# The fifth product of each hidden block of an expert tile on 64 partitions, two blocks side by side, and one PSUM bank per block

## The chip, the core and the metric

One NeuronCore of a Trainium2 chip runs the whole program in one launch. The metric is the device time in microseconds, lower is better. The kernel before takes 467.79 us (median of 3 runs, 466.98 to 468.55).

## The reference

The input is x[8, 192, 16, 16] in float32. Three layers follow each other: a small convolutional attention along rows, a linear attention with 12 heads over 192 channels, and a mixture of 8 experts of which every token takes its best 2. Only the last one is touched by the change:

```python
combine = jnp.sum(topk_gates[:, :, None] * jax.nn.one_hot(topk_idx, E, dtype=x.dtype), axis=1)
out = jnp.zeros_like(x_flat)
for e in range(E):
    h = jax.nn.gelu(x_flat @ w1[e] + b1[e], approximate=False)
    y = h @ w2[e] + b2[e]
    out = out + combine[:, e:e + 1] * y
```

There are 2048 tokens, D = 192 channels, F = 768 hidden channels and E = 8 experts.

## The kernel before

Everything is written by hand for five engines, with semaphores between them. The first half (both attentions, the layer norms, the gate and the routing) lasts to about 260 us of the profiled execution. In it, GpSimd splits the expert weights into a high and a low part, each representable in the matmul's reduced float type. `split_up(e)` (L646 to L659) does it for the first layer: `hi` and `lo` for channels 0 to 127, and `far` for channels 128 to 191, whose high part stands on partitions 0 to 63 and whose low part on partitions 64 to 127 (the subtraction at L658 writes the lower half of the partitions only). The sync engine stores each expert's result in HBM and loads the next raw weights (L566 to L570). The same GpSimd queue then goes on to `split_down` and to the layer norm's small steps (L709, L715, L727).

The second half is the expert loop. The routing has sorted the tokens' slots by expert into NT = 23 tiles of 256 slots. For each tile j:

- SP loads the expert's split first-layer weights into `u_ring` (L601, three slots), when ScalarE has finished the GELUs of tile j - 3 (L597).
- GpSimd gathers the tile's rows from HBM into `rows_in` (L742, three slots), up to three tiles ahead.
- TensorE turns the rows (`turn_rows`, L1440 and L1441, into bank 4); ScalarE casts them to `gz_hi` (L869) and VectorE makes the rest `gz_lo` (L1145). Chunk 0 holds channels 0 to 127. Chunk 1 holds channels 128 to 191 twice, on partitions 0 to 63 and again on 64 to 127.
- `hidden(j)` (L1445 to L1456) makes six blocks of 128 hidden channels, five products each: `u_hi` x `hi[0]`, `u_hi` x `lo[0]`, `u_lo` x `hi[0]`, `u_far` x `hi[1]`, `u_far` x `lo[1]`. All five use 128 partitions and 256 columns. Two blocks share one of four PSUM banks, so eight blocks fit; `h_filled` counts the blocks, and the GELU of either block waits for both (L874).
- ScalarE applies the GELU to each block twice, L882 to `h_hi` and L883 to `h_f`; VectorE makes `h_lo` (L1163).
- `project(j)` (L1458 to L1471) is 24 products into banks 5 and 6.
- ScalarE and VectorE scale the result into `y_out` (L892, L1171), four halves deep; GpSimd adds each half to the accumulator in HBM with an indirect DMA (`add_rows`, L753). The first half of a tile waits until both adds of the tile before have landed (L752).

TensorE's order is `hidden(j)`, `turn_rows(j+1)`, `project(j-1)`. ScalarE's order is six GELU pairs, `split_rows(j+1)`, `half_out(j-1)`. GpSimd's is `gather_rows(j+3)`, `add_rows(j-2)`. After the loop SP waits for all adds (L615), the sum is loaded, turned and stored.

Of the kernel before, what the change touches and what calls it, by code (L numbers as in the profile page):

```python
# [7 lines left out]
F32R = mybir.dt.float32r  # L8
# [3 lines left out]
ALU = mybir.AluOpType  # L12
# [3 lines left out]
P = 128  # L16
# [4 lines left out]
CB = C - P  # L21
# [12 lines left out]
E, F = 8, 768  # L34
KT = F // P
# [3 lines left out]
SLOTS = 256  # L39
# [7 lines left out]
U_SLOTS = 3  # L47
# [15 lines left out]
RING = 7  # L63
Z_RING = 3
LOADS = ((0, 1), (1, 2), (2, 4), (4, 6), (6, 8))
LAST_WARM = 14


def schedule():
# [98 lines left out]
def conv_attn_moe_kernel(nc, x_rows, x_tok, w_qkv0, wc_t, gamma, w_kqv, b_kq, b_v, w_feat, proj_t, proj_b, gate_w,  # L168
# [8 lines left out]
    with ExitStack() as ctx:  # L177
# [15 lines left out]
        bank = [ctx.enter_context(nc.psum_tensor(f"bank{i}", [P, 512], F32)) for i in range(8)]  # L193
# [69 lines left out]
        first = Region(own.at, end_at)  # L263
# [63 lines left out]
        u_ring = [ring.tile(f"u_ring{k}", [UROW], F32R) for k in range(U_SLOTS)]  # L327
# [97 lines left out]
        u_part = sem("u_part")  # L425
# [8 lines left out]
        h_filled = sem("h_filled")  # L434
        gelu_done = sem("gelu_done")
# [61 lines left out]
        def wait_pos(eng, s, value):  # L497

            if not isinstance(value, int) or value > 0:
                eng.wait_ge(s, value)  # L500
# [10 lines left out]
        def token_rows_of(table, u, cols):  # L511
            return table[u * 2 * P:(u + 1) * 2 * P, cols].rearrange("(k p) c -> p k c", p=P)

        block = ctx.enter_context(nc.Block())


        @block.sync
        def _(sp):
# [13 lines left out]
            for part, lo, hi in ((slice(0, P), 0, 0), (slice(0, CB), 1, 0), (slice(CB, P), 1, 0)):  # L532
                src = w_kqv[0:P] if lo == 0 else w_kqv[P:C]
# [28 lines left out]
            for k in range(2):  # L562
                rows = slice(T + k * P, T + (k + 1) * P)
                sp.dma_start(z_dram[rows], blank[:, 0:ROW]).then_inc(pads_stored, 16)
                sp.dma_start(acc_dram[rows], blank[:, 0:C]).then_inc(pads_stored, 16)
            for e in range(E):  # L566
                sp.wait_ge(u_part, 4 * (e + 1))
                sp.dma_start(u_dram[e * P:(e + 1) * P], u_split[e % 2][:]).then_inc(u_stored[e % 2], 16)
                if e + 2 < E:
                    load_w1(e + 2)  # L570

            for u in range(BATCH):
                m = BATCH + u
# [54 lines left out]
        def _(pool):  # L628
# [17 lines left out]
            def split_up(e):  # L646

                raw, to = w1_raw[e % 2], u_split[e % 2]
                pool.wait_ge(ld_w1[e % 2], 32 * (e // 2 + 1))
                if e >= 2:  # L650
                    pool.wait_ge(u_stored[e % 2], 16 * (e // 2))
                hi, lo, far = to[:, 0:F], to[:, F:2 * F], to[:, 2 * F:3 * F]
                nc.gpsimd.tensor_copy(hi.bitcast(F32R), raw[:, 0:F]).then_inc(u_part, 1)
                nc.gpsimd.tensor_copy(far.bitcast(F32R), raw[:, F:2 * F]).then_inc(u_part, 1)
                pool.wait_ge(u_part, 4 * e + 1)
                nc.gpsimd.tensor_tensor(lo.bitcast(F32R), raw[:, 0:F], hi, ALU.subtract).then_inc(u_part, 1)
                pool.wait_ge(u_part, 4 * e + 3)
                nc.gpsimd.tensor_tensor(far[CB:P].bitcast(F32R), raw[CB:P, F:2 * F], far[CB:P], ALU.subtract).then_inc(u_part, 1)  # L658
                pool.wait_ge(u_part, 4 * e + 4)  # L659

            def load_w2(n):

# [41 lines left out]
            for step, i in order:  # L704
                if step == "stats":
                    ln, u = i
                    m = ln * BATCH + u
# [65 lines left out]
        def _(act):  # L773
            for step, i in order:
# [33 lines left out]
                elif step == "z" and i[0] == 1:  # L808

                    u = i[1]  # L810
                    m = BATCH + u
# [3 lines left out]
                    mm = m - Z_RING  # L815
                    act.wait_ge(filled, JOB["zT", (mm // BATCH, mm % BATCH), 0] + 1)
                    for k in range(2):
                        t = 2 * u + k
# [33 lines left out]
                elif step == "route":  # L852
                    lo, hi = GROUPS[i]
# [17 lines left out]

            def gelu_tile(j, m):

                act.wait_ge(h_filled, KT * j + 2 * (m // 2) + 2)  # L874
                if m == 0 and j >= 2:
                    act.wait_ge(out_filled, 2 * (j - 1))
                if m % 2 == 0:
                    wait_pos(act, h_done, 3 * j + m // 2 - 2)
                q = 3 * j + m // 2
                src = bank[q % 4][:, (m % 2) * SLOTS:(m % 2 + 1) * SLOTS]  # L880
                bias = u_ring[j % U_SLOTS][:, 3 * F + m:3 * F + m + 1].bitcast(F32)
                nc.scalar.activation(h_hi[j % 2][:, m], src, ACT.Gelu, bias=bias)  # L882
                nc.scalar.activation(h_f[:, q % 3, m % 2], src, ACT.Gelu, bias=bias).then_inc(gelu_done, 1)  # L883
# [306 lines left out]
        def _(pe):  # L1190
            mm = nc.tensor.matmul

            def split_sum(dst, terms):

                for k, (a, b) in enumerate(terms):
                    ins = mm(dst, a, b, start=(k == 0), stop=(k == len(terms) - 1))  # L1196
                return ins
# [11 lines left out]
            for step, i in order:  # L1209
# [34 lines left out]
                elif step == "attn":  # L1244
# [7 lines left out]
                    for t in range(LT):  # L1252
                        ins = mm(attn_bank[rows, 0:L], v_t[:, t, WW * i:WW * i + 32], beta_t[:, i % 2, t], start=(t == 0),  # L1253
                                 stop=(t == LT - 1))
# [190 lines left out]
            def hidden(j):  # L1445

                pe.wait_ge(u_landed[j % U_SLOTS], 16 * (j // U_SLOTS + 1))
                pe.wait_ge(gz_lo_done, j + 1)
                hi, lo = ([g[j % 2][:, c].rearrange("p k t -> p (k t)") for c in range(2)] for g in (gz_hi, gz_lo))
                for m in range(KT):  # L1450
                    q = 3 * j + m // 2
                    if m % 2 == 0:
                        wait_pos(pe, gelu_done, 2 * (q - 3))
                    u_hi, u_lo, u_far = (u_ring[j % U_SLOTS][:, part * F + m * P:part * F + (m + 1) * P] for part in range(3))
                    split_sum(bank[q % 4][:, (m % 2) * SLOTS:(m % 2 + 1) * SLOTS],
                              ((u_hi, hi[0]), (u_hi, lo[0]), (u_lo, hi[0]), (u_far, hi[1]), (u_far, lo[1]))).then_inc(h_filled, 1)  # L1456

            def project(j):  # L1458

# [118 lines left out]
```

## Time and profile before

| | |
|---|---|
| median of the runs | 467.79 us |
| the profiled execution | 471.74 us |
| its span, first to last instruction | 469.9 us |
| TensorE's mean granted clock in it | 0.855 of full |
| share of the span: TensorE matmuls | 86% |
| VectorE / ScalarE / GpSimd | 52% / 45% / 49% |

The profiled execution is some 4 us longer than the median; 2 us of that lie outside its span. Times in the rows are microseconds from the first instruction. "Busy" for TensorE is time in which a matmul record is open, and matmuls overlap in the pipe, so the distance between starts tells more than the length of one.

### The profile page before, as it was taken

The page shows a single profiled execution, that of the slowest core. Times are in us where ns is not written, and L with a number is a line of the kernel's source. Part 1 is how long each engine was busy: PE and PEld are TensorE (multiplying, and loading weights), DVE is VectorE, ACT ScalarE, POOL GpSimd, SP SyncE. Part 2 cuts the span into 40 slices and gives each one's busy share as a digit, 9 for nine tenths or more (in the row PEclk, how much of TensorE's full clock was granted, in tenths as well). Part 3 has the DMA queues.
Part 4 walks back from the last instruction along what each step waited for, and adds up shares of the span by engine and source line. Part 5 has one row for each costly group of instructions (what it writes and reads, how often), then busy time and mean ns, then how long its engine had stood idle before and what let it go on. Part 6 is the DMA issues. An engine that isn't in the chain of part 4 may idle for free.

```text
span 469.9 us, 7118 instructions
## 1 busy us (share of the span) xinstructions
PE 402.0 (86%) x2379; PEld 330.3 (70%) x2379; DVE 243.9 (52%) x620; ACT 209.4 (45%) x523; POOL 231.4 (49%) x222
## 2 busy tenths in 40 slices
PE   8987987899999999557333679999999999999965
PEld 5753444587787667435321579999999999999935
DVE  0248887886451354554679535455454544545302
ACT  1024444434433232111200177878777787877502
POOL 0267879723800174233300645576777767665430
PEclk8559999989999985555555599999999999999996
DMA  7999986100110033011103695777778787783347
GB/s 150 256 308 314 329 294 253 51 1 0 52 52 0 0 96 95 24 54 43 26 0 105 211 326 175 246 219 206 238 197 249 207 233 227 204 247 39 33 65 231
DMA packets 35948, 71.16 MB, mean 151 GB/s; under 512 B 10288, under 2 KB 27272, under 8 KB 31944
## 3 DMA queue, kind: packets, MB, share of 16 engines
q1 hardware_dynamic: 25064, 55.36, 35.9%
q0 software_dynamic: 9696, 14.28, 14.4%
q10 hardware_dynamic: 1152, 1.05, 0.7%
q8 instruction: 20, 0.33, 0.3%
q14 instruction: 16, 0.13, 0.1%
HBM read 50.92 MB, written 19.76 MB: 150 GB/s over the span
## 4 chain that ended last, share of the span: by engine, by line
PE 47%; DVE 15%; DMA 14%; issue 5%; POOL 5%; ACT 2%; SPq 0%; POOLq 0%; DVEq 0%; ACTq 0%
PE bank L1196 16%; DMA acc_dram<-y_out,token_rows 12%; PE bank L1469 5%; POOL acc_dram L753 4%; DVE scores_e L971 3%; PE bank L1368 3%; PE bank L1470 3%; PE bank L1367 2%; PE bank L1339 2%; DVE in_block L1110 2%; DVE in_lane L1108 1%; PE bank L1253 1%; PE bank L1348 1%; PE bank L1349 1%; DMA t_tok<-acc_dram 1%
## 5 line engine op out<-in xcount | busy, mean ns | idle before, releaser
L753 POOL DMA_INDIRECT acc_dram<-y_out,token_rows x46 | 74.4, 1618 | 44.9 <-DMA acc_dram<-y_out,token_rows 35.3
L1163 DVE TENSOR_TENSOR h_lo<-h_f,h_hi 128x512 fp32r<-128x512 f32 x69 | 47.9, 694 | 82.4 <-ACT h_f L883 82.4
L1196 PE MATMUL bank<-gz_hi,u_ring 128*128 128x256 f32 x414 | 85.4, 287 | 4.4 <-DVE gz_lo L1145 4.4
L1469 PE MATMUL bank<-d_all,h_hi 128*128 x276 | 82.1, 364 | 0.0
L882 ACT ACTIVATE h_hi<-bank,u_ring 128x256 fp32r<-128x256 f32 x138 | 69.5, 504 | 21.3 <-PE bank L1196 21.3
L742 POOL DMA_INDIRECT rows_in<-z_dram,token_rows x46 | 46.6, 1012 | 55.8 <-DVE token_rows L1136 32.9
L1196 PE MATMUL bank<-gz_lo,u_ring 128*128 128x256 f32 x276 | 73.8, 285 | 0.0
L1196 PEld LDWEIGHTS bank<-gz_hi,u_ring 128*128 128x128 f32 x414 | 69.7, 192 | 5.0 <-issue 5.0
L883 ACT ACTIVATE h_f<-bank,u_ring 128x256 f32<-128x256 f32 x138 | 70.3, 510 | 0.0
L1470 PE MATMUL bank<-d_all,h_lo 128*128 x276 | 69.3, 251 | 0.0
L1196 PEld LDWEIGHTS bank<-gz_lo,u_ring 128*128 128x128 f32 x276 | 53.1, 192 | 0.0
L1470 PEld LDWEIGHTS bank<-d_all,h_lo 128*128 128x128 f32 x276 | 52.7, 191 | 0.0
L1469 PEld LDWEIGHTS bank<-d_all,h_hi 128*128 128x128 f32 x276 | 51.8, 188 | 0.2 <-issue 0.2
L709 POOL TENSOR_SCALAR var_eps<-mean_var 128x2 f32<-128x2 f32 x16 | 3.8, 238 | 75.1 <-DVE mean_var L985 74.9
L892 ACT ACTIVATE y_out<-bank,gate_of 128x192 f32<-128x192 f32 x46 | 21.7, 472 | 23.9 <-PE bank L1470 23.9
L1196 PE MATMUL bank<-gate_hl,z_hi 128*128 128x16 f32 x32 | 9.9, 351 | 23.6 <-DVE z_hi L1003 23.3
L971 DVE TENSOR_SCALAR scores_e<-scores_e,row_rec 128x384 f32<-128x384 f32 x24 | 27.1, 1183 | 0.3
L1196 PEld LDWEIGHTS bank<-gate_hl,z_hi 128*128 128x128 f32 x32 | 8.8, 307 | 25.0 <-DVE z_hi L1003 24.4
L1171 DVE SCALAR_TENSOR_TENSOR y_out<-bank,gate_of,y_out 128x192 f32<-128x192 f32 x46 | 19.0, 414 | 9.3 <-ACT y_out L892 9.3
L790 ACT ACTIVATE scores_e<-bank,neg_max 128x384 f32<-128x384 f32 x24 | 13.7, 578 | 20.6 <-issue 11.7
L824 ACT CAST z_hi<-bank 128x512 fp32r<-128x512 f32 x16 | 9.3, 586 | 30.5 <-PE bank L1285 30.3
L851 ACT COPY y_t<-bank 128x512 f32<-128x512 f32 x8 | 4.7, 586 | 34.5 <-PE bank L1357 34.5
(201 smaller groups left out, 836.4 us busy)
## 6 DMA issues: line engine op xcount, KB each, us to landing
u_ring<-u_dram SPq DMA_DIRECT2D x23, 1155.0 KB, 5.4
u_dram<-u_split SPq DMA_DIRECT2D x8, 1155.0 KB, 5.3
w_raw<-in_w_dram SPq DMA_DIRECT2D x8, 768.0 KB, 6.6
w_raw<-in_w_dram POOLq DMA_DIRECT2D x6, 576.0 KB, 4.2
t_tok<-in_x_tok_dram SPq DMA_DIRECT2D x1, 1536.0 KB, 8.7
z_dram<-z_tok SPq DMA_DIRECT2D x8, 192.0 KB, 2.0
acc_dram<-t_tok SPq DMA_DIRECT2D x8, 192.0 KB, 3.7
w_raw<-in_w_dram SPq DMA_DIRECT2D x2, 576.0 KB, 8.1
```

The lines of the kernel that those rows point to most:

```text
L742: nc.gpsimd.indirect_dma_start(rows_in[slot][:, k], None, z_dram, bass.IndirectOffsetOnAxis(ap=token_rows[:, h:h + 1], axis=0)).then_inc(r ...
L753: nc.gpsimd.indirect_dma_start(acc_dram, bass.IndirectOffsetOnAxis(ap=token_rows[:, h:h + 1], axis=0), y_out[:, h % 4], None, compute_op=A ...
L882: nc.scalar.activation(h_hi[j % 2][:, m], src, ACT.Gelu, bias=bias)
L883: nc.scalar.activation(h_f[:, q % 3, m % 2], src, ACT.Gelu, bias=bias).then_inc(gelu_done, 1)
L892: nc.scalar.activation(y_out[:, h % 4], bank[5 + k][:, 0:C], ACT.Copy, scale=gate_of[:, h % 8:h % 8 + 1]).then_inc(y_half, 1)
L971: nc.vector.tensor_scalar(e, e, row_rec[:, i, q:q + 1], None, ALU.mult).then_inc(beta_done, 1)
L1163: nc.vector.tensor_tensor(h_lo[j % 2][:, two], h_f[:, q % 3], h_hi[j % 2][:, two].bitcast(F32), ALU.subtract).then_inc(h_done, 1)
L1171: nc.vector.scalar_tensor_tensor(out=y_out[:, h % 4], in0=bank[5 + k][:, C:2 * C], scalar=gate_of[:, h % 8:h % 8 + 1], in1=y_out[:, h % 4] ...
L1196: ins = mm(dst, a, b, start=(k == 0), stop=(k == len(terms) - 1))
L1368: ins = mm(dst, y_t[CB:P, i % 2, k, P:], proj_bb[CB:P], start=False, stop=True)
L1469: mm(bank[5 + k][:, 0:2 * C], h_hi[j % 2][:, f, tok], row, start=(f == 0), stop=False)
L1470: ins = mm(bank[5 + k][:, 0:C], h_lo[j % 2][:, f, tok], row[:, 0:C], start=False, stop=(f == KT - 1))
```

## The change

In `hidden`, a block's first four products are unchanged. The fifth, `u_far` x `lo[1]`, uses only 64 of the 128 partitions: 0 to 63 for the even block of a pair, 64 to 127 for the odd one. The four products of both blocks are issued first, then the two narrow ones behind each other. They write to different PSUM banks, since each block now has a bank of its own: five banks (0 to 3 and 7) in turn, of which a block uses 256 columns. A block waits for the GELU of the block five before it, and a GELU waits for its own block alone.

For the odd blocks the part of `u_far` that the narrow product reads must be the high part on partitions 64 to 127, so `split_up` writes the low part there for even blocks and on partitions 0 to 63 for odd blocks: two subtractions of 64 partitions by 384 elements, in runs of 128, stand in place of one of 64 by 768. The low part of the weights times the low part of the rows is no longer summed. `u_part` counts five steps per expert and not four.

```diff
+HIDDEN_BANKS = (0, 1, 2, 3, RING)
...
+        def hidden_bank(j, m):
+
+            return bank[HIDDEN_BANKS[(KT * j + m) % len(HIDDEN_BANKS)]][:, 0:SLOTS]
...
-                sp.wait_ge(u_part, 4 * (e + 1))
+                sp.wait_ge(u_part, 5 * (e + 1))
...
-                nc.gpsimd.tensor_tensor(far[CB:P].bitcast(F32R), raw[CB:P, F:2 * F], far[CB:P], ALU.subtract).then_inc(u_part, 1)
-                pool.wait_ge(u_part, 4 * e + 4)
+                for k, rows in enumerate((slice(CB, P), slice(0, CB))):
+                    by_parity = [t.rearrange("p (m k c) -> p m k c", k=2, c=P)[:, :, k] for t in (far[rows], raw[rows, F:2 * F])]
+                    nc.gpsimd.tensor_tensor(by_parity[0].bitcast(F32R), by_parity[1], by_parity[0],
+                                            ALU.subtract).then_inc(u_part, 1)
+                pool.wait_ge(u_part, 5 * e + 5)
...
-                act.wait_ge(h_filled, KT * j + 2 * (m // 2) + 2)
+                act.wait_ge(h_filled, KT * j + m + 1)
...
-                src = bank[q % 4][:, (m % 2) * SLOTS:(m % 2 + 1) * SLOTS]
+                src = hidden_bank(j, m)
...
-                for m in range(KT):
-                    q = 3 * j + m // 2
-                    if m % 2 == 0:
-                        wait_pos(pe, gelu_done, 2 * (q - 3))
-                    u_hi, u_lo, u_far = (u_ring[j % U_SLOTS][:, part * F + m * P:part * F + (m + 1) * P] for part in range(3))
-                    split_sum(bank[q % 4][:, (m % 2) * SLOTS:(m % 2 + 1) * SLOTS],
-                              ((u_hi, hi[0]), (u_hi, lo[0]), (u_lo, hi[0]), (u_far, hi[1]), (u_far, lo[1]))).then_inc(h_filled, 1)
+                for first in range(0, KT, 2):
+                    far = []
+                    for m in (first, first + 1):
+                        wait_pos(pe, gelu_done, KT * j + m + 1 - len(HIDDEN_BANKS))
+                        u_hi, u_lo, u_far = (u_ring[j % U_SLOTS][:, part * F + m * P:part * F + (m + 1) * P] for part in range(3))
+                        for k, (w, z) in enumerate(((u_hi, hi[0]), (u_hi, lo[0]), (u_lo, hi[0]), (u_far, hi[1]))):
+                            mm(hidden_bank(j, m), w, z, start=(k == 0), stop=False)
+                        far.append(u_far)
+                    for m, w, rows in ((first, far[0], slice(0, CB)), (first + 1, far[1], slice(CB, P))):
+                        mm(hidden_bank(j, m), w[rows], lo[1][rows], start=False, stop=True).then_inc(h_filled, 1)
```

## Rows read from the trace of the kernel before

**Rows 1.** Windows view, TensorE alone: stretch, busy (instructions), granted clock, DMA share, GB/s
```profile
277.10:433.70 156.60, 156.59 (x1218) 1.00 0.74 210
```

**Rows 2.** Chain of waits in order of time, 277 us to the end: start, length, what
```profile
277.11 3.84 PE bank L1196 x30
...
351.91 3.56 PE bank L1196 x30
...
388.14 0.95 POOL acc_dram L753
...
395.45 1.12 POOL acc_dram L753
...
443.59 1.55 POOL acc_dram L753
...
449.77 1.55 POOL acc_dram L753
```

**Rows 3.** Timeline of one tile: start, length, engine, line, tiles [idle before, and releaser]
```profile
300.95 0.48 ACT L882 ACTIVATE h_hi<-bank,u_ring 128x256 fp32r<-128x256 f32 x1 [0.79 <-PE bank L1196]
...
305.24 0.67 ACT L869 CAST gz_hi<-bank 128x512 fp32r<-128x512 f32 x1
...
306.08 0.68 DVE L1145 TENSOR_TENSOR gz_lo<-bank,gz_hi 128x512 fp32r<-128x512 f32 x1
...
307.01 0.30 PE L1196 MATMUL bank<-gz_hi,u_ring 128*128 128x256 f32 x1
...
308.41 0.48 ACT L882 ACTIVATE h_hi<-bank,u_ring 128x256 fp32r<-128x256 f32 x1 [0.78 <-PE bank L1196]
308.78 0.47 ACT L883 ACTIVATE h_f<-bank,u_ring 128x256 f32<-128x256 f32 x1
```

**Rows 4.** Timeline, SP's queue, 387 to 390 us
```profile
388.19 0.34 SPq L601 DMA_DIRECT2D u_ring<-u_dram  x1
```

**Rows 5.** Timeline of VectorE, the last two tiles' results
```profile
440.29 0.41 DVE L1171 SCALAR_TENSOR_TENSOR y_out<-bank,gate_of,y_out 128x192 f32<-128x192 f32 x1
...
445.12 0.42 DVE L1171 SCALAR_TENSOR_TENSOR y_out<-bank,gate_of,y_out 128x192 f32<-128x192 f32 x1 [1.29 <-ACT y_out L892]
```

**Rows 6.** Timeline of TensorE, 157 us: 64*128 and 128*128 products in turn
```profile
157.15 0.59 PE L1368 MATMUL bank<-proj_bb,y_t 64*128 64x192 f32 x2
157.66 0.59 PE L1367 MATMUL bank<-proj_a,y_t 128*128 128x192 f32 x2
158.19 0.59 PE L1368 MATMUL bank<-proj_bb,y_t 64*128 64x192 f32 x2
...
161.22 0.44 PE L1349 MATMUL bank<-kv_b,qpb 64*128 64x68 f32 x2
161.58 0.50 PE L1348 MATMUL bank<-kv_a,qpa 128*128 128x136 f32 x2
```

**Rows 7.** Timeline of TensorE, 98 us: one long run of 24*128 products
```profile
98.43 2.86 PE L1274 MATMUL bank<-wc_g,attn_t 24*128 24x192 f32 x16
101.23 0.75 PE L1196 MATMUL bank<-z_hi,kqv_hi 128*128 128x512 f32 x1
```

**Rows 8.** Windows view, TensorE alone: around rows 6, and around L1423's 32*128 products
```profile
157.14:168.90 11.76, 11.76 (x63) 1.00 0.08 24
...
259.10:263.00 3.90, 3.84 (x32) 0.50 0.12 22
```

**Rows 9.** Groups by line and form, GpSimd: busy us, mean ns | idle before
```profile
L658 POOL TENSOR_TENSOR u_split<-w_raw,u_split 64x768 fp32r<-64x768 f32 x8 | 14.5, 1807 | 0.6
L692 POOL TENSOR_TENSOR d_all<-w_raw,d_all 128x1152 fp32r<-128x1152 f32 x5 | 13.2, 2631 | 0.4
...
L676 POOL TENSOR_TENSOR d_all<-w_raw,d_all 128x576 fp32r<-128x576 f32 x6 | 8.7, 1451 | 0.5
```

**Rows 10.** Timeline, GpSimd's split and what follows it, 66 to 92 us
```profile
66.91 0.82 POOL L653 CAST u_split<-w_raw 128x768 fp32r<-128x768 f32 x1 [1.40 <-DMA u_split<-in_b_dram]
...
84.76 0.67 DVE L993 TENSOR_SCALAR z_tok<-t_tok,mean_var,rstd 128x192 f32<-128x192 f32 x2 [0.51 <-POOL rstd L715]
```

More of the change, by code:

```diff
@@ L654, in split_up @@
                 nc.gpsimd.tensor_copy(far.bitcast(F32R), raw[:, F:2 * F]).then_inc(u_part, 1)
-                pool.wait_ge(u_part, 4 * e + 1)
+                pool.wait_ge(u_part, 5 * e + 1)
                 nc.gpsimd.tensor_tensor(lo.bitcast(F32R), raw[:, 0:F], hi, ALU.subtract).then_inc(u_part, 1)
-                pool.wait_ge(u_part, 4 * e + 3)
-                nc.gpsimd.tensor_tensor(far[CB:P].bitcast(F32R), raw[CB:P, F:2 * F], far[CB:P], ALU.subtract).then_inc(u_part, 1)
-                pool.wait_ge(u_part, 4 * e + 4)
+                pool.wait_ge(u_part, 5 * e + 3)
+                for k, rows in enumerate((slice(CB, P), slice(0, CB))):
[3 more added lines that the diff above has]
+                pool.wait_ge(u_part, 5 * e + 5)
             def load_w2(n):
```

## The prediction

> **What bounds the kernel now.** I read the windows view of the expert loop first, then the chain of waits, then the timeline of one tile, and last the stretches of the first half that hold a product on 64 partitions. In the loop TensorE has a matmul open in 156.59 of 156.60 us, at the full granted clock, which is the 2.4 GHz level [rows 1]. The chain shows the beat: a hidden stage starts at 277.11 and the tenth after it at 351.91, so a tile takes 7.48 us, and the 30 products of one hidden stage take 3.56 us, 0.119 us each [rows 2].
>
> Two other loops run at nearly that beat, and each matters here. The first goes over ScalarE and VectorE: from the start of a hidden stage 1.40 us to the first GELU, from the first GELU 4.29 us to the cast of the next rows, 1.52 us to the end of `gz_lo`, and 0.25 us to the next hidden stage [rows 3]. These add up to 7.46 us, so this chain is hardly slack. The second is the adds on GpSimd. In the second half of the loop the chain of waits runs through them: an add starts at 388.14, the next tile's at 395.45 [rows 2]. The load of `u_ring` starts at 388.19 [rows 4], so an add lands only about when that load is through, and its pace is the loads' pace, which ScalarE's GELUs set (L597). The adds run late all the time. The second last tile's first half is ready at 440.70 [rows 5] and its add starts at 443.59 [rows 2], 2.9 us after. The last result is ready at 445.54 [rows 5], but its tile's first add starts at 449.77 [rows 2].
>
> **The fifth product.** The sum of slots looks good: two wide products become two narrow ones that could share one slot, 9 slots per pair of blocks and not 10, less 0.119 us. But between the eighth and the ninth, and again behind the tenth, TensorE changes from products on 128 partitions to products on 64 and back. The trace of before has such changes. At 157 us products on 64*128 and 128*128 alternate, and one of two passes with 192 columns takes 0.51 to 0.53 us from its start to the start of the next [rows 6]. At 98 us 16 passes of 192 columns stand in one run without a change, and from their start to the start of what follows are 2.80 us [rows 7]. With p for a pass and b for a change, 2p + b = 0.52 and 16p + b = 2.80: p = 0.163 us and b = 0.194 us. The narrow 68-column product gives the upper end: 0.36 us to the next start [rows 6], less two passes of 0.163 x 68/136 x 136/192 = 0.058, leaves 0.245 us. So a change costs 0.19 to 0.25 us, and I take 0.194, since the 192-column rows are nearest to 256 columns. In that stretch the granted clock is full too [rows 8].
>
> The Trainium skill, page "TensorEngine Tiling (Array Packing)", section "Key Properties", says that a change of the tiling mode drains TensorE, while a change of tile within a mode does not. The trace agrees with it: b is 0.194 us where the modes alternate and nothing of the kind stands between the 16 passes of one mode.
>
> Do the two narrow products overlap at all? The nearest rows are the 32 passes of L1423, which stand on four groups of 32 partitions in turn. They are over in 3.84 us at half the clock [rows 8]. One behind the other they would take 32 x 2 x 0.163 = 10.4 us. So products on different partitions do run side by side, and I count the pair as one slot.
>
> A pair of blocks then takes 9 x 0.119 + 2 x 0.194 = 1.459 us and not 10 x 0.119 = 1.190: 0.269 us more, and 0.81 us more for the three pairs of a tile. All of it lies on TensorE's path, which has no idle time to take it up. The tile goes from 7.48 to 8.29 us. From the second tile on 22 hidden stages stand ahead of the second last result: 22 x 0.81 = 17.8 us. The first tile runs at the loop's cold start, partly behind ScalarE; I add 0.3 us for it (0 to 0.8). With 0.245 us a change costs 0.37 us a pair, 24.5 us in all; with two slots for the narrow products 0.39 us a pair.
>
> **Banks and waits.** A block now waits for the GELU five blocks back. The tightest is the sixth block: its first product comes about 2 x 1.459 + 4 x 0.119 = 3.4 us into the stage, and the second GELU of the first block ends at 309.25, 2.24 us into it [rows 3]. 1.1 us of slack, so the wait costs nothing; if the cover were gone it would delay TensorE by what is missing. The finer GELU wait lets the first block go with its own product, but that product now ends at about the time at which the whole pair did before. The last pair is complete some 4.4 us into the stage; two blocks of GELU (4.29/6 = 0.72 each), the cast and `gz_lo` (1.52) follow: 7.4 us, under 8.29. So TensorE stays the bound and the ScalarE chain falls behind it.
>
> **GpSimd's split.** One subtraction of 64x768 (1.807 us) becomes two of 64x384. The trace has 1.451 us for 576 elements and 2.631 us for 1152 [rows 9]: 2.05 ns an element and 0.27 us fixed, so 1.06 us for 384, and 0.3 us more per expert. The bounds are 0 (the elements are the same in number) and 0.4 (the runs of 128 and one more semaphore). Experts alternate between two buffers, and the next split waits for a load that waits for the store behind the split before [rows 10]. So the delays add along e = 0, 1, 3, 5, 7: 1.5 us at the end. Nothing covers it there: the layer norm's reciprocal roots are queued behind on GpSimd, and VectorE already waits 0.51 us for the first of them [rows 10]. The third and fourth of them feed the first `kqv`, and TensorE follows that order to the loop. I take 1.2 us (0 to 1.8). SP's stores and loads past the new count of `u_part` shift with it and nothing else is queued there.
>
> **The end.** At 8.29 us a tile the adds, which keep a pace of 7.31 us behind a load [rows 2], catch up with the results. At the end the add of the second last tile starts not 2.9 us but some 0.4 us after its half is ready (my estimate; the nearest row is the 0.25 us from VectorE's end to TensorE's start in [rows 3]). From there two adds run as before, 6.18 us apart [rows 2]. The tail is 2.5 us shorter (1 to 2.5).
>
> **The sum.** 17.8 + 0.3 + 1.2 - 2.5 = 16.8 us. On the profiled span of 469.9 us that is 486.7; the profiled execution of 471.74 us is 4 us above the median of 467.79, so the measured median should go from 467.8 to 484.6 us. The forecast's own bounds: 481 (no cost on GpSimd, 0.25 us a pair) to 492 (0.245 us a change).
>
> **The rivals.**
> 1. The change of mode is free for these products and the pair really takes 9 slots: faster. Then TensorE needs 7.12 us a tile, but the ScalarE chain takes over: 7.46, less 0.12 for the earlier first block, less 0 to 0.1 of slack in its last step, about 7.27. The gain is 0.2 us a tile over the 18 tiles that set the last loads, since behind them the adds set the end as before: -3.6 + 1.2 = -2.4, 465.4 us. It wins if b is under 0.06 us, half a slot. [rows 6, 7] speak against it; for it speaks only that they are products of another float type, with two passes. The Trainium skill, page "TensorE: Matmul & The Clock Gate", section "Measured speedup vs the span model", counts only some 4 ns for each further tile of a packed group, and no change of mode: by that this rival would hold.
> 2. Only half of b is paid, because the load of the next weights is hidden: 0.097 us a change, 0.075 us a pair, 0.225 a tile: 22 x 0.225 + 0.1 + 1.2 - 1.5 = 4.8, 472.6 us. b holds a wait for the array and a first pass that is late; if the narrow weights could be loaded ahead, one half would go. Against it: in [rows 6] the whole of b is paid at each change.
> 3. The two narrow products don't run side by side, so the change doesn't do what it says: 10 slots and 2b, 0.388 us a pair, 1.16 a tile: 25.6 + 0.4 + 1.2 - 2.5 = 24.7, 492.5 us. For it: the weights of both must be loaded after the change, and only one load may run at a time. Against it: [rows 8].
> 4. The gaps lower the granted clock in the loop. In [rows 6, 8] changes follow each other at the full clock, so I give it little; it would be far above 500 us.
>
> **How the numbers follow.** The forecast has 0.55, rival 1 0.10, rival 2 0.13, rival 3 0.18, rival 4 0.04. The likeliest time is 484.6 us. The range that leaves out no more than 2 in 10 takes in rivals 2 and 3 and leaves out 1 and 4: 472 to 494. A measurement of this kernel tells some 0.3%, 1.4 us, from no change. Rival 1 is 0.5% below, so 0.09 for faster; between rivals 1 and 2 lies 0.03 for no change; the rest, 0.88, is slower.
>
> **What would show it.** In the profile of after, the timeline of a hidden stage should show two narrow products (64*128) that start within 0.12 us of each other, a gap of about 0.19 us more than a slot ahead of them and behind them, and hidden stages 8.3 us apart. The chain of waits should go through TensorE to the last tile, and the adds should start within 1 us of their results. The split should show 16 subtractions of 64x384 at about 1.06 us, and the first `kqv` 1 us later. Starts 7.2 to 7.3 us apart would make the whole forecast wrong; 7.7 would be rival 2, 8.6 rival 3.

## The result, and the profile after

The changed kernel takes 488.43 us (median of 4 runs, 487.37 to 489.25). The kernel before, on the same chip, takes 468.17 us (4 runs, 466.98 to 470.15). The comparison of the runs gives a ratio of 1.0401 with a 95% interval of 1.0352 to 1.0451: slower, by some 17 to 20 us. The profiled execution of after took 489.0 us, its span is 487.2 us.

The page of after, TensorE's busy row, the shares of the chain that ended last, and the group of the new product (busy us, mean ns of one | idle before):

```profile
PE 419.0 (86%) x2379; PEld 327.9 (67%) x2379; DVE 240.7 (49%) x620; ACT 211.4 (43%) x523; POOL 237.6 (49%) x230
...
PE 62%; DVE 11%; DMA 11%; POOL 6%; SPq 5%; issue 3%; ACT 0%; POOLq 0%; DVEq 0%
...
L1467 PE MATMUL bank<-gz_lo,u_ring 64*128 64x256 f32 x138 | 27.2, 391 | 0.0
```

TensorE's share is 86% as before, of a span that is 17 us longer. The product count is the same, 138 of them are narrow, and none has idle time ahead of it. So the loss is no wait that a busy share would show.

The timeline of TensorE in after over one pair of blocks (start, length, engine, line, tiles):

```profile
315.15 0.28 PE L1464 MATMUL bank<-gz_lo,u_ring 128*128 128x256 f32 x1
315.26 0.39 PE L1464 MATMUL bank<-gz_hi,u_ring 128*128 128x256 f32 x2
315.59 0.39 PE L1467 MATMUL bank<-gz_lo,u_ring 64*128 64x256 f32 x2
315.90 0.39 PE L1464 MATMUL bank<-gz_hi,u_ring 128*128 128x256 f32 x1
316.13 0.28 PE L1464 MATMUL bank<-gz_lo,u_ring 128*128 128x256 f32 x1
...
317.01 0.39 PE L1467 MATMUL bank<-gz_lo,u_ring 64*128 64x256 f32 x2
317.33 0.39 PE L1464 MATMUL bank<-gz_hi,u_ring 128*128 128x256 f32 x1
```

A wide product inside a run starts 0.11 to 0.12 us behind the one before it (315.15, 315.26). The pair, from 315.90 to 317.33, takes 1.43 us; ten slots of [rows 2] would be 1.19. The two narrow products are one row and the next wide one starts 0.31 us behind them; in their single records they start 3 to 4 ns apart. So they do run side by side, and the rest is the change of mode. Where its time goes, TensorE's weight loads of the same stretch show:

```profile
315.03 0.19 PEld L1464 LDWEIGHTS bank<-gz_lo,u_ring 128*128 128x128 f32 x1
315.15 0.31 PEld L1464 LDWEIGHTS bank<-gz_hi,u_ring 128*128 128x128 f32 x2
315.59 0.19 PEld L1467 LDWEIGHTS bank<-gz_lo,u_ring 64*128 64x128 f32 x2
315.90 0.19 PEld L1464 LDWEIGHTS bank<-gz_hi,u_ring 128*128 128x128 f32 x1
316.01 0.19 PEld L1464 LDWEIGHTS bank<-gz_lo,u_ring 128*128 128x128 f32 x1
```

Inside a run a load starts a slot ahead of its product (315.03 for 315.15, 316.01 for 316.13). At a change it starts only with its product (315.59, 315.90), so the load isn't hidden there. The second wide product behind the change is late as well: it follows the first after 0.23 us (315.90, 316.13) and not after 0.12.

The chain of waits in after, in order of time (start, length, what):

```profile
298.26 0.98 PE bank L1464 x8
...
445.80 0.97 PE bank L1464 x8
...
454.01 0.98 PE bank L1464 x8
...
460.60 0.43 DVE y_out L1179
461.02 0.27 issue
461.29 1.55 POOL acc_dram L761
...
467.45 1.55 POOL acc_dram L761
469.00 0.30 POOLq L178
469.30 3.44 DMA acc_dram<-y_out,token_rows
472.74 0.02 issue
```

From 298.26 to 454.01 lie 19 stages, 8.20 us each; [rows 2] had 7.48. The adds, which in [rows 2] were in the chain in the second half of the loop, come into it only at 461.29, 0.27 us behind the result that they wait for.

### The profile page after: what moved, and what is told of

It is laid out like the page before. It is cut to its first block, busy times and chain, and to the rows that moved or that the text cites. A ratio compares the mean times of both kernels' runs of the same rounds, so it can differ in the third digit from the quotient of the medians.

```text
span 487.2 us, 7126 instructions
## 1 busy us (share of the span) xinstructions
PE 419.0 (86%) x2379; PEld 327.9 (67%) x2379; DVE 240.7 (49%) x620; ACT 211.4 (43%) x523; POOL 237.6 (49%) x230
## 4 chain that ended last, share of the span: by engine, by line
PE 62%; DVE 11%; DMA 11%; POOL 6%; SPq 5%; issue 3%; ACT 0%; POOLq 0%; DVEq 0%
PE bank L1464 15%; PE bank L1480 10%; PE bank L1204 7%; PE bank L1481 5%; DMA u_dram<-u_split 4%; PE bank L1467 4%; PE bank L1376 2%; DMA u_split<-in_b_dram 2%; PE bank L1375 2%; POOL u_split L665 2%; PE bank L1448 2%; PE bank L1347 2%; DMA u_ring<-u_dram 2%; POOL u_split L661 2%; DVE in_block L1118 1%
## 5 line engine op out<-in xcount | busy, mean ns | idle before, releaser
L761 POOL DMA_INDIRECT acc_dram<-y_out,token_rows x46 | 80.4, 1747 | 29.9 <-DVE y_out L1179 14.6
L750 POOL DMA_INDIRECT rows_in<-z_dram,token_rows x46 | 45.4, 988 | 82.9 <-DVE gate_of L1163 41.5
L890 ACT ACTIVATE h_hi<-bank,u_ring 128x256 fp32r<-128x256 f32 x138 | 66.4, 481 | 25.0 <-PE bank L1467 25.0
L1464 PEld LDWEIGHTS bank<-gz_hi,u_ring 128*128 128x128 f32 x414 | 65.7, 195 | 10.7 <-issue 5.0
L891 ACT ACTIVATE h_f<-bank,u_ring 128x256 f32<-128x256 f32 x138 | 66.6, 483 | 0.0
L1464 PE MATMUL bank<-gz_lo,u_ring 128*128 128x256 f32 x138 | 39.7, 288 | 0.0
L900 ACT ACTIVATE y_out<-bank,gate_of 128x192 f32<-128x192 f32 x46 | 19.4, 421 | 37.2 <-DMA acc_dram<-y_out,token_rows 19.5
L1467 PE MATMUL bank<-gz_lo,u_ring 64*128 64x256 f32 x138 | 27.2, 391 | 0.0
L1464 PEld LDWEIGHTS bank<-gz_lo,u_ring 128*128 128x128 f32 x138 | 27.1, 196 | 0.0
L979 DVE TENSOR_SCALAR scores_e<-scores_e,row_rec 128x384 f32<-128x384 f32 x24 | 23.4, 1027 | 0.3
```

Of the source, the lines that this page charges most:

```text
L750: nc.gpsimd.indirect_dma_start(rows_in[slot][:, k], None, z_dram, bass.IndirectOffsetOnAxis(ap=token_rows[:, h:h + 1], axis=0)).then_inc(r ...
L761: nc.gpsimd.indirect_dma_start(acc_dram, bass.IndirectOffsetOnAxis(ap=token_rows[:, h:h + 1], axis=0), y_out[:, h % 4], None, compute_op=A ...
L900: nc.scalar.activation(y_out[:, h % 4], bank[5 + k][:, 0:C], ACT.Copy, scale=gate_of[:, h % 8:h % 8 + 1]).then_inc(y_half, 1)
L979: nc.vector.tensor_scalar(e, e, row_rec[:, i, q:q + 1], None, ALU.mult).then_inc(beta_done, 1)
L1464: mm(hidden_bank(j, m), w, z, start=(k == 0), stop=False)
L1467: mm(hidden_bank(j, m), w[rows], lo[1][rows], start=False, stop=True).then_inc(h_filled, 1)
```

## Where the 17.3 us of the two traces are

The stretches of the two profiled spans (469.9 and 487.2 us), by the starts of the hidden stages (the first is stage 0):

| stretch | before | after | difference | by the prediction |
|---|---|---|---|---|
| start to stage 0 | 268.34 | 269.71 | +1.37 | +1.2 |
| stage 0 to stage 2 | 16.30 | 20.19 | +3.89 | +1.1 |
| stage 2 to stage 22 | 149.10 | 163.95 | +14.85 | +16.2 |
| stage 22 to the last result | 11.79 | 12.32 | +0.53 | +0.8 |
| last result to the last add's landing | 9.57 | 6.57 | -3.00 | -2.5 |
| from there to the end | 14.84 | 14.46 | -0.38 | 0 |
| sum | | | +17.3 | +16.8 |

The sum is nearly the one forecast, but two of its rows are not. The beginning of the loop costs 2.8 us more than forecast, and the running stages 1.35 us less. The windows view of TensorE in after shows it (stretch, busy (instructions), granted clock, DMA share, GB/s):

```profile
272.00:276.00 4.00, 4.00 (x26) 0.84 0.98 398
276.00:280.00 4.00, 1.56 (x13) 1.00 0.73 273
280.00:284.00 4.00, 4.00 (x18) 0.51 0.76 297
284.00:288.00 4.00, 4.00 (x21) 0.63 0.05 19
288.00:292.00 4.00, 4.00 (x31) 1.00 0.83 299
```

TensorE is idle for 2.44 us from 276.26 on, and in the stage behind that its clock is at the 1.2 GHz level from about 280 to about 287 us. In before the engine is idle for 2.90 us at the same place and the clock stays at 1.00 through the following windows.

## The experiments

Medians of the kernel before moved between the comparisons: 468.17, 472.41, 472.70 and 473.51 us. So each kernel is compared with before of its own comparison, and what a stage costs is read from the traces. The mean stage is the distance from the start of stage 2 to that of stage 22, over 20:

| kernel | stage 2 | stage 22 | mean stage |
|---|---|---|---|
| before | 284.64 | 433.74 | 7.455 |
| after | 289.90 | 453.85 | 8.198 |
| both fifth products wide | 282.24 | 431.33 | 7.455 |
| split alone | 282.56 | 431.65 | 7.455 |
| banks and waits alone | 286.16 | 435.25 | 7.455 |
| four changes per pair | 297.29 | 491.37 | 9.704 |
| both on one half | 291.54 | 462.51 | 8.548 |
| one stay per tile | 288.32 | 437.24 | 7.446 |
| no fifth product | 287.38 | 423.44 | 6.803 |

My theory was the forecast's: the change of mode costs, each time, and nothing else in the loop does. The rivals were the split, the banks and their waits, and narrow products that don't overlap.

**The kernel before once more.** No edit; it shows the spread between executions.

> The kernel before once more, for a second profile. The first profiled execution was 471.7 us against a median of 468. If that was a stretch of lower granted clock in the first half or at the loop's start, this profile should show the same 7.46 us between hidden stages and the same tail, with the difference ahead of them.

473.84 us. The stage is 7.455 and the tail as in [rows 2, 5], but the first `kqv` product starts at 95.43, not 92.61 us. The first half moves by some 3 us from one execution to the next; a term of 1 us there can't be read from a single pair of traces.

**After, with both fifth products on 128 partitions.** They stay at the end of the pair; weights, banks, waits and split are those of after.

```diff
-                        mm(hidden_bank(j, m), w[rows], lo[1][rows], start=False, stop=True).then_inc(h_filled, 1)
+                        mm(hidden_bank(j, m), w, lo[1], start=False, stop=True).then_inc(h_filled, 1)
```

> The changed kernel, with its banks, its waits, its order (eight wide products, then the two fifth ones) and its split of the weights, but the two fifth products use all 128 partitions. So only the change from 128 to 64 partitions and back is undone. Theory (each change of mode costs about 0.2 us on TensorE): the start-to-start time of the hidden stages falls from 8.20 us to the 7.46 us of the kernel before, and the whole time to that of the kernel before plus what the split costs in the first half, 469 to 472 us. Rival (the order, the five banks or the finer waits cost the time): the stages stay at 8.1 to 8.2 us and the time above 483 us.

474.56 us beside 472.41, ratio 1.0084 (1.0029 to 1.0139). The stage is back at 7.455. The same 30 products in the same order and banks take no longer than before, so all 0.743 us per stage belong to the narrow form. What is left of the loss, 0.3 to 1.4%, is outside the stages.

**Before, with the new split alone.**

```diff
...
-                nc.gpsimd.tensor_tensor(far[CB:P].bitcast(F32R), raw[CB:P, F:2 * F], far[CB:P], ALU.subtract).then_inc(u_part, 1)
...
+                for k, rows in enumerate((slice(CB, P), slice(0, CB))):
+                    by_parity = [t.rearrange("p (m k c) -> p m k c", k=2, c=P)[:, :, k] for t in (far[rows], raw[rows, F:2 * F])]
+                    nc.gpsimd.tensor_tensor(by_parity[0].bitcast(F32R), by_parity[1], by_parity[0],
+                                            ALU.subtract).then_inc(u_part, 1)
...
```

> The kernel before with GpSimd's split of the changed kernel alone: two subtractions of 64x384 in place of one of 64x768, the count of u_part at five; TensorE's products are as before. Theory: each expert's split is 0.25 us longer, the last one ends 1.5 to 3.2 us later than before (78.13 us in the trace of before, 81.30 in that of after), and the first kqv products and the whole time follow by 1 to 3 us: 469 to 471 us. Rival (there is room in the first half): the first kqv products start at the same time and the whole time stays within 0.3%.

472.93 beside 472.41, ratio 1.0034 (0.9987 to 1.008): not told from no change. In the trace the last split ends at 81.84 us, 3.7 us after that of before (78.14), and the first `kqv` starts at 96.16.

**Before, with the five banks and the finer waits alone.**

```diff
...
-                act.wait_ge(h_filled, KT * j + 2 * (m // 2) + 2)
+                act.wait_ge(h_filled, KT * j + m + 1)
...
-                    if m % 2 == 0:
-                        wait_pos(pe, gelu_done, 2 * (q - 3))
+                    wait_pos(pe, gelu_done, KT * j + m + 1 - len(HIDDEN_BANKS))
...
-                    split_sum(bank[q % 4][:, (m % 2) * SLOTS:(m % 2 + 1) * SLOTS],
+                    split_sum(hidden_bank(j, m),
```

> The kernel before with one PSUM bank per block, five banks in turn, and a GELU that waits for its own block alone; the split and all five wide products, block after block, are as before. Theory (TensorE bounds the loop, banks and waits cost nothing): hidden stages 7.46 us apart, whole time within 0.3% of before. Rival (five blocks are too few and TensorE waits for GELUs): stages over 7.6 us apart, 471 us or more. Second rival (ScalarE's chain bounds the loop as much as TensorE does, and an earlier first GELU helps): stages under 7.4, 466 us.

471.59 beside 472.41, ratio 0.9993 (0.9944 to 1.0042), stage 7.455. Banks and waits cost nothing and give nothing.

**After, with each narrow product directly behind its own block.** Four changes per pair, and no two narrow products side by side.

```diff
-                    far = []
...
-                        far.append(u_far)
-                    for m, w, rows in ((first, far[0], slice(0, CB)), (first + 1, far[1], slice(CB, P))):
-                        mm(hidden_bank(j, m), w[rows], lo[1][rows], start=False, stop=True).then_inc(h_filled, 1)
+                        rows = slice(0, CB) if m % 2 == 0 else slice(CB, P)
+                        mm(hidden_bank(j, m), u_far[rows], lo[1][rows], start=False, stop=True).then_inc(h_filled, 1)
```

> The changed kernel with each narrow product directly behind its own block's four wide ones, so no two stand side by side and the number of mode changes doubles from 6 to 12 per tile; the number of products is the same. In the trace of the changed kernel a pair of blocks takes 1.42 us; eight wide products of it are 0.93, so one stay in the 64-partition mode costs 0.49 us. Theory (the price is per change): six stays of 0.49 us in place of three, hidden stages 8.20 + 1.47 = 9.7 us apart, whole time about 520 us. Rival (the price is per narrow product): stages stay near 8.2 us.

527.99 us, stage 9.704. Against before nothing is saved and 12 changes are paid: (9.704 - 7.455) / 12 = 0.187 us a change. The time is 8 us above the 520 expected, and that lies ahead of the running stages: the first two take 27.48 us, 7.3 more than in after, and the granted clock is at the 1.2 GHz level until about 294.7 us, 25 us into the loop (TensorE's windows of this kernel):

```profile
288.00:292.00 4.00, 4.00 (x14) 0.50 0.00 0
292.00:296.00 4.00, 4.00 (x20) 0.66 0.28 57
296.00:300.00 4.00, 4.00 (x26) 1.00 0.76 310
```

**After, with both narrow products on partitions 0 to 63**, and the old split. The odd blocks' weights stand there anyway.

```diff
...
-                    for m, w, rows in ((first, far[0], slice(0, CB)), (first + 1, far[1], slice(CB, P))):
+                    for m, w, rows in ((first, far[0], slice(0, CB)), (first + 1, far[1], slice(0, CB))):
```

> The changed kernel with both narrow products on partitions 0 to 63, the split as in the kernel before. Mode changes stay at 6 per tile. In the trace of the changed kernel the two narrow products of a pair start 3 ns apart. Theory (they really run side by side on different halves): here the second must wait for the first, 0.11 to 0.22 us more per pair, hidden stages 8.5 to 8.9 us apart. Rival (the records start together but the products run one behind the other anyway): stages stay at 8.20 us. Whole time by the theory 495 to 503 us.

497.93 us, stage 8.548, 0.35 us more than after, 0.117 a pair. TensorE's timeline of this kernel over one pair:

```profile
319.48 0.40 PE L1461 MATMUL bank<-gz_hi,u_ring 128*128 128x256 f32 x2
319.81 0.49 PE L1464 MATMUL bank<-gz_lo,u_ring 64*128 64x256 f32 x2
320.23 0.39 PE L1461 MATMUL bank<-gz_hi,u_ring 128*128 128x256 f32 x1
```

The next wide product starts 0.42 us behind the first narrow one, in after 0.31 us: on one half the two stand one behind the other, and two halves save one slot. Rival 3 is out.

**After, without the fifth product.**

```diff
...
-                            mm(hidden_bank(j, m), w, z, start=(k == 0), stop=False)
+                            ins = mm(hidden_bank(j, m), w, z, start=(k == 0), stop=(k == 3))
+                        ins.then_inc(h_filled, 1)
...
-                    for m, w, rows in ((first, far[0], slice(0, CB)), (first + 1, far[1], slice(CB, P))):
-                        mm(hidden_bank(j, m), w[rows], lo[1][rows], start=False, stop=True).then_inc(h_filled, 1)
```

> The changed kernel without the fifth product: the high part of the far weights times the low part of the far rows is left out, so each block is four wide products and no mode changes. It shows what would bound the loop if the narrow products were free. TensorE alone would need 7.46 - 12 x 0.117 - ... = about 6.75 us a tile (six products of 0.119 us fewer). Theory (the chain over ScalarE and VectorE, 7.2 to 7.3 us, or the adds take over): stages 7.15 to 7.3 us apart and a whole time of 464 to 468 us, split included. Rival (TensorE alone bounds): stages 6.75 apart, whole time 455 us or less.

462.52 beside 472.70, ratio 0.9744 (0.9668 to 0.982). The stage is 6.803, under the 7.15 to 7.3 at which I held the ScalarE chain to stop it. That chain was shortened too: a GELU waits for the four products of its own block, and the first one starts 0.74 us into the stage, in before 1.41. By the prediction's own sum the chain is then 7.46 less 0.67, 6.79 us, so this run doesn't test the 7.27 us of rival 1. Six slots of 0.12 fewer are 6.74 for TensorE alone, so all six fifth products together cost 0.65 us a stage, less than the 0.74 us that the change adds. The adds fall behind again: the second last tile's starts 5.81 us after its result.

**After, with the six narrow products of a tile in one stay.** They open the blocks' sums, three side-by-side pairs, and the 24 wide ones follow: two changes per tile and not six. The sixth block shares the bank of the fourth, whose GELU waits for both, and the first narrow product waits for all GELUs of the tile before.

```diff
...
+                wait_pos(pe, gelu_done, KT * j)
...
+                for m in range(KT):
+                    rows = slice(0, CB) if m % 2 == 0 else slice(CB, P)
+                    mm(hidden_bank(j, m), parts[m][2][rows], lo[1][rows], start=(m < 5), stop=False, skip_group_check=True)
+                for m, (u_hi, u_lo, u_far) in enumerate(parts):
+                    for k, (w, z) in enumerate(((u_hi, hi[0]), (u_hi, lo[0]), (u_lo, hi[0]), (u_far, hi[1]))):
+                        ins = mm(hidden_bank(j, m), w, z, start=False, stop=(k == 3), skip_group_check=True)
+                    ins.then_inc(h_filled, 1)
```

> The changed kernel with all six narrow products of a tile ahead of the 24 wide ones, in one stay in the 64-partition mode, so 2 mode changes per tile in place of 6. Blocks 3 and 5 share a bank, and the GELU of block 3 waits for both. Theory (price per change): one stay costs about 0.49 us plus two more rounds of 0.12 side by side, 0.72 us, as much as the six wide products that it replaces: stages 7.4 to 7.6 us apart, whole time 468 to 474 us with the split's cost. Rival (price per narrow product or per pair): stages at 8.2 us, 485 us or more.

475.48 beside 472.70, ratio 1.009 (1.0043 to 1.0137); stage 7.446. TensorE's timeline where the stay begins and ends:

```profile
303.01 0.25 PE L1480 MATMUL bank<-d_all,h_lo 128*128 x1
303.20 0.61 PE L1462 MATMUL bank<-gz_lo,u_ring 64*128 64x256 f32 x6
303.74 0.39 PE L1465 MATMUL bank<-gz_hi,u_ring 128*128 128x256 f32 x1
303.97 0.28 PE L1465 MATMUL bank<-gz_lo,u_ring 128*128 128x256 f32 x1
```

Three slots saved, two changes paid, and the stage is that of before within 0.01 us: here one change costs about one and a half slots. The loss of 0.9% is outside these stages, as with both products wide. In the trace some of it stands in the first two stages: 17.87 us, in the two traces of before 16.30 and 16.68, and the granted clock falls there too (0.59 from 280 to 284 us). No order of these products that I ran beats before.

**After once more.** For the beginning of the loop.

> The changed kernel once more, for a second profile and beside the next kernel. In its first profile the second tile's hidden stage ran at half the granted clock from about 281 to 286 us, behind 2.4 us without products, and the second and third stage start 11.2 us apart and not 8.2. Theory (this belongs to the changed kernel): the same here, 11 to 12 us. Rival (a chance of that run): 8.2 to 8.5 us.

489.41 beside 473.51, ratio 1.0378 (1.0283 to 1.0474); mean stage 8.201, and the first two stages take 20.33 us. The same TensorE windows:

```profile
272.00:276.00 4.00, 3.64 (x16) 0.51 0.86 358
276.00:280.00 4.00, 2.37 (x15) 0.91 0.50 158
280.00:284.00 4.00, 4.00 (x22) 0.66 0.53 210
284.00:288.00 4.00, 4.00 (x31) 1.00 0.25 65
```

The fall, to 0.66 in a window, is there again, behind an idle time of 2.0 us.

**After, with the idle time ahead of the second stage filled.** Four products of zeros into a bank that nothing reads yet.

```diff
                     turn_rows(j + 1)
+                    if j == 0:
+                        for _ in range(4):
+                            mm(bank[5][:, 0:L], blank[:, 0:P], blank[:], start=True, stop=True)
```

> The changed kernel with four added products of zeros (128x384 in two passes, about 2.6 us at the full clock) into a bank that is free then, in TensorE's idle time between the first tile's turned rows and the second tile's hidden stage. Theory (the idle time, with the thinner hidden stages on either side of it, lets the granted clock fall): the clock stays at full, the second and third stage start 8.2 us apart, and the whole time is about 3 us below the changed kernel's. Rival (the mode changes alone lower it at that place): still 11 us, the same whole time. The distance of the later stages stays at 8.20 us by both.

486.29 us beside 489.41 for after, ratio to before 1.032 (1.022 to 1.0419); the intervals of the two overlap, so the 3.1 us of the medians are not settled by the times. The windows are plain:

```profile
266.00:272.00 6.00, 6.00 (x34) 0.79 0.96 360
272.00:276.00 4.00, 4.00 (x21) 1.00 0.73 252
276.00:280.00 4.00, 4.00 (x31) 1.00 0.67 259
280.00:284.00 4.00, 4.00 (x31) 1.00 0.53 180
```

The clock no longer falls, the first two stages take 17.20 us in place of 20.19 and 20.33, and the second one of these takes 8.26, a normal stage. So the fall needs that idle time, and the fall cost the 3 us.

**Before, with a second copy of the high part in each expert's split** (0.82 us more per expert), for what a longer split costs.

```diff
...
                 nc.gpsimd.tensor_copy(hi.bitcast(F32R), raw[:, 0:F]).then_inc(u_part, 1)
+                pool.wait_ge(u_part, 5 * e + 1)
+                nc.gpsimd.tensor_copy(hi.bitcast(F32R), raw[:, 0:F]).then_inc(u_part, 1)
...
```

> The kernel before with one copy more in GpSimd's split of each expert (the high part is written twice, 0.82 us), so the split is longer by about three times of what the change adds (0.25 us). Products are as before. Theory (the split of the last expert is on the path or close to it): its end moves from 78 to about 84 to 86 us, the first kqv products start at 99 to 102 us and not at 93 to 96, and the whole time grows by 4 to 8 us. Rival (the attention's own path covers it): the first kqv products stay within 93 to 96.5 us and the whole time within 0.3%.

476.92 beside 473.51, ratio 1.0101 (1.0051 to 1.0151). The split ended at 81.72, earlier than expected and no later than with the change's 0.25 us per expert; the first `kqv` started at 96.09, and the chain of waits led to it through the attention's `scores_e`, not the split. The kernel is slower, but the trace doesn't show the price going through the split. This one decides little.

## Why the prediction was right, and where not

**The mode change: right.** 0.194 us from [rows 6, 7], taken from products of other widths; 0.187 by the kernel with twelve changes, and (0.743 + 3 x 0.117) / 6 = 0.182 by after itself. A stage cost 0.743 us more, not 0.81. Rival 1, the free change, is out: its 465.4 would have needed stages 7.27 us apart. Rival 2, half the price, would have needed 7.7, and they are 8.20 us apart; the rows of the weight loads show that the loads don't start ahead at a change. The Trainium skill, page "TensorE: Matmul & The Clock Gate", section "Measured speedup vs the span model", counts some 4 ns for each further tile of a packed group. The trace agrees, with 3 to 4 ns between the narrow products. The Trainium skill, page "TensorEngine Tiling (Array Packing)", section "Key Properties", says that a change of the tiling mode drains TensorE. The trace agrees with that too: each change costs 0.182 to 0.187 us, and this cost decided here.

**Banks, waits and the ScalarE chain: right.** Banks alone changed nothing. The chain fell behind TensorE by what was worked out (7.4 under 8.29). After's timeline of VectorE has the last step ahead of the hidden stage that starts at 314.54:

```profile
312.94 0.69 DVE L1153 TENSOR_TENSOR gz_lo<-bank,gz_hi 128x512 fp32r<-128x512 f32 x1
```

It ends 0.91 us ahead of TensorE's start; in [rows 3] it was 0.25.

**The end: right, a little short.** The adds caught up; -3.0 us measured, -2.5 taken, and so outside the 1 to 2.5 that were stated. The second last tile's add starts 0.27 us behind its result, where 0.4 was estimated. Another 0.3 us is the last result itself, which follows the second last tile's first one after 5.15 us and not 4.84.

**The beginning of the loop: wrong.** The step "The first tile runs at the loop's cold start, partly behind ScalarE; I add 0.3 us for it (0 to 0.8)" failed. The first two stages cost 3.89 us more; 0.74 is the second one's own change, so some 3.1 us stand where 0.3 stood. It is a small form of rival 4, which I had looked for only in the running loop: there the clock stays at 1.00, and [rows 8] showed the right thing about the wrong place. Narrow products seem to be no condition for it: without any fifth product the clock fell at the same place, behind 2.11 us of idle time (TensorE's windows of that kernel). That rests on one trace, of the longest execution of its kernel, so it is a hint and no proof.

```profile
276.00:280.00 4.00, 1.89 (x14) 0.92 1.04 387
280.00:284.00 4.00, 4.00 (x26) 0.66 0.84 328
```

Over all the traces the fall goes with the products and not with the length of the gap. In the six whose fifth products are all wide (before twice, both wide, split alone, banks alone, longer split) the clock stayed at 1.00 behind 2.1 to 2.9 us of idle time. In the five whose fifth products are narrow or left out and whose gap wasn't filled (after twice, both on one half, one stay per tile, no fifth product) it fell behind 2.0 to 3.3 us, and with four changes per pair it had not risen before the gap at all. So the fall is the change's, and no chance of one execution. What in the stage ahead of the gap decides it stays open.

**GpSimd's split: its size right, what it does to the loop not.** The new subtractions took less than the 1.06 us predicted (groups of GpSimd in after, 20 to 90 us: busy, mean ns):

```profile
L665 POOL TENSOR_TENSOR u_split<-w_raw,u_split 64x384 fp32r<-64x384 f32 x16 | 15.9, 994 | 1.2
```

That is 0.25 us more per expert than [rows 9]. Yet the split ended 3.2 us later than before's: the step "So the delays add along e = 0, 1, 3, 5, 7: 1.5 us at the end" was too small. The chain of after, 66 to 76 us, and GpSimd's timeline at the last split, in after and then in before:

```profile
66.73 5.28 DMA u_dram<-u_split
72.00 0.02 issue
72.02 1.99 DMA u_split<-in_b_dram
74.02 1.58 issue
```

```profile
71.95 2.06 POOL L665 TENSOR_TENSOR u_split<-w_raw,u_split 64x384 fp32r<-64x384 f32 x2
75.60 0.82 POOL L658 CAST u_split<-w_raw 128x768 fp32r<-128x768 f32 x1 [1.59 <-issue]
...
70.35 1.80 POOL L658 TENSOR_TENSOR u_split<-w_raw,u_split 64x768 fp32r<-64x768 f32 x1
72.89 0.82 POOL L653 CAST u_split<-w_raw 128x768 fp32r<-128x768 f32 x1 [0.73 <-DMA u_split<-in_b_dram]
```

SP itself stands in `load_w1` until a store has landed (72.00), and only then issues the small load of `b1` for which the next split waits: at 72.02, in before at 70.70. So a late split delays a store, and the store a load, as the prediction has it. But the last split starts 2.7 us later than in before, and only 1.9 of that is the split ahead of it, which ends at 74.01 and not at 72.15; by the chain the load has landed at 74.02. The other 0.9 us is a longer gap, 1.59 and not 0.73 us. In after it is "issue": GpSimd waits for nothing that the profile shows. In the eight traces with the new split this gap is 0.4 to 1.6 us, in four with the old one 0.1 to 0.7. Its cause stays open.

With the old split these four traces end it at 78.14, 78.89, 76.99 and 78.99 us; with the new one eight end it between 78.66 and 81.84, on average 2.3 us later. The first `kqv` comes at 92.61 to 95.77 with the old split and at 94.48 to 96.35 with the new one, 0.8 us later on average; without the 92.61 of before's first trace it is 0.1. The chain of waits to it runs through the split in five of the eight traces with the new one, and through the attention in the other three and in all four with the old one. So the split does come onto the path, but the attention beside it is nearly as late.

The step "TensorE follows that order to the loop" failed. Over these twelve traces the loop starts 170.0 to 175.9 us behind the first `kqv`: at 268.3 to 270.7 us with the old split, at 265.1 to 271.5 with the new one. So the +1.37 that stands beside +1.2 in the table is luck. By the whole times the split alone costs 0.34% (-0.13 to 0.8), which doesn't tell the term of 1.2 us from none, and the run with the longer split didn't settle it.

**The sum.** The predicted 16.8 us stand beside 17.3 in the traces because the misses cancel, which is luck: +2.8 at the beginning, -1.6 in the stages from the third on, -0.5 and -0.4 at the end, +0.2 in the first half. The median came out 3.8 us above the forecast. The sum had been put on a median 4 us below the execution from which the rows came, while after's profiled execution lies within 0.6 us of its own median. So I take this part of the miss for the spread between executions, of which the first half shows 3 us, and for no step of the change; in the second comparison after lies 17.9 us above before (1.0378). That is argued and not shown. The lower bound of 481 comes to 482 by its own terms (22 x 0.75 + 0.3 - 2.5 = 14.3).

## What to carry to other kernels

A product on half the array saves at most half a slot, and each switch between the two forms costs about one and a half slots here: count the switches before the slots, and read their price from any place of the trace where the forms alternate. Here packing broke even, in the stage, only with six narrow products in one stay; two at a time lost. And where the engine waits at the start of a loop, look at its granted clock behind the wait: here the fall cost 3.0 us, more than the 2.44 us of the wait itself.

## What the runs showed of the hardware that I had not expected

An idle time of 2.0 to 2.4 us of TensorE between two stages of after was followed by a granted clock of 1.2 GHz in the next stage, for some 7 us in its first trace; an idle time of 2.9 us in before was not. The two narrow products started 3 to 4 ns apart, though each has a weight load of its own. Twelve changes in a stage, 0.187 us each, left the clock of the running loop at its full level once it had risen, but it rose only at about 294.7 us, 25 us into the loop.
